# One wide comparison for the column marks, and attention with the greater exponent taken before a single exponential

## What was changed

The column of each edge is kept as 16-bit numbers, each twice, and the four comparisons of a granule (one for each row of 125 edges, against a per-partition scalar) become one comparison over 4 x 314 elements. In attention, with leaky_relu as the greater of z and 0.2z, the second score is taken out of the maximum: VectorE makes max(d0 + 0.8s, d1) of a tile in one instruction, two tiles ahead of the tile that it weighs, ScalarE takes one exponential of it in place with 0.2s as bias, and VectorE multiplies by the count as before. There are five buffers of 1250 for it in place of two of 2 x 1250. The first load of the second head's `d_bc` stands before the last of three pieces of the counts and `h`, where it stood behind it.

```diff
-        col_t = sb("col_t", [P, GT, NG], F32)
+        col_t = sb("col_t", [P, GT, NG, 2], F16)
-        cols = sb("cols", [P, SW], F16)
+        cols = sb("cols", [P, SW + 1], F16)
...
-                        for q in range(GT):
-                            at = bass.ds((m % MARKS) * GT + q, 1)
-                            last = dve.tensor_scalar(b1h[:, at, 0:SW], cols[:, :].unsqueeze(1), col_t[:, q, bass.ds(g, 1)], None,
-                                                     ALU.is_equal)
-                        last.then_inc(onehot_ready, 1)
+                        dve.tensor_tensor(b1h[:, bass.ds((m % MARKS) * GT, GT), :].rearrange("p q (c t) -> p q c t", t=2),
+                                          cols[:, :].rearrange("p (o c t) -> p o c t", o=1, t=2)
+                                          .broadcast_to([P, GT, (SW + 1) // 2, 2]),
+                                          col_t[:, :, bass.ds(g, 1), :].broadcast_to([P, GT, (SW + 1) // 2, 2]), ALU.is_equal
+                                          ).then_inc(onehot_ready, 1)
...
-                    dve.tensor_copy(src_score[:, l, :, :], turned[:, :, 0:H])
+                    dve.tensor_scalar(src_score[:, l, :, :], turned[:, :, 0:H], 1.0 - NEG_SLOPE, None, ALU.mult)
...
-    EB = 2
+    XB = 5
+    LEAD = 2
...
-                load_d(0, 1)
+                    if n == 1:
+                        load_d(0, 1)
...
-                        sp.wait_ge(e_made, g * (2 * NT) + (k * NT + NT))
+                        sp.wait_ge(x_made, g * (2 * NT) + (k * NT + NT))
...
-                    act.wait_ge(q_made, T + 1)
-                    act.activation(e[:, i % EB, 0, :], d_bc[:, k, 0, :], ACT.Exp, bias=src_flat[:, bass.ds(at, 1)])
-                    act.activation(e[:, i % EB, 1, :], d_bc[:, k, 1, :], ACT.Exp, bias=src_flat2[:, bass.ds(at, 1)]
-                                   ).then_inc(e_made, 1)
+                    act.wait_ge(x_made, T + 1)
+                    act.activation(x[:, i % XB, :], x[:, i % XB, :], ACT.Exp, bias=src_flat2[:, bass.ds(at, 1)]
+                                   ).then_inc(exped, 1)
...
+                def greater(g, k, i):
+                    T = (g * 2 + k) * NT + i
+                    at = (g // 2) * ((NT - 1) * H) + g * 2 + (k + 4 * i)
+                    if i == 0:
+                        dve.wait_ge(d_in[k], g * LANDED + LANDED)
+                    dve.wait_ge(q_made, T + 1)
+                    dve.scalar_tensor_tensor(out=x[:, i % XB, :], in0=d_bc[:, k, 0, :], scalar=src_flat[:, bass.ds(at, 1)],
+                                             in1=d_bc[:, k, 1, :], op0=ALU.add, op1=ALU.max).then_inc(x_made, 1)
...
-                def weigh(g, k, i):
+                def weigh(g, k, i, more):
...
+                    if i + LEAD < NT:
+                        greater(g, k, i + LEAD)
+                    elif more:
+                        greater(g + (k + 1) // 2, (k + 1) % 2, i + LEAD - NT)
                     T = (g * 2 + k) * NT + i
-                    dve.wait_ge(e_made, T + 1)
-                    dve.tensor_tensor(e[:, i % EB, 0, :], e[:, i % EB, 0, :], e[:, i % EB, 1, :], ALU.max
-                                      ).then_inc(greater, 1)
                     dve.wait_ge(q_used, T + 1)
-                    dve.wait_ge(greater, T + 1)
-                    dve.scalar_tensor_tensor(out=q[:, i % QB, :], in0=e[:, i % EB, 0, :], scalar=1.0,
+                    dve.wait_ge(exped, T + 1)
+                    dve.scalar_tensor_tensor(out=q[:, i % QB, :], in0=x[:, i % XB, :], scalar=1.0,
                                              in1=cntt[:, i, :], op0=ALU.min, op1=ALU.mult).then_inc(q_made, 1)
...
-                dve.sem_inc(q_made, EB)
+                dve.sem_inc(q_made, XB)
+                for i in range(LEAD):
+                    greater(0, 0, i)
```

More of the change, by code:

```diff
@@ L282, in _ @@
                                    pattern=[[-1, 128]], channel_multiplier=1).then_inc(ident_ready, 1)
-                pool.iota(cols[:, :], [[1, SW]], base=0, channel_multiplier=0, **opt).then_inc(iotas, 1)
+                pool.iota(cols[:, :], [[1, SW + 1]], base=0, channel_multiplier=0, **opt).then_inc(iotas, 1)
                 pool.iota(base[:, :], [[-BD * SQ, NB]], base=0, channel_multiplier=0, **opt).then_inc(iotas, 1)
@@ L458, in _ @@
                 dve.tensor_copy(key_t[:, :], ps_t[:, 0, 0:ET]).then_inc(keys_kept, 1)
-                step(dve.tensor_copy(col_t.rearrange("p q g -> p (q g)"), ps_t[:, 1, 0:ET]))
+                step(dve.tensor_copy(col_t.rearrange("p q g t -> p (q g) t"), ps_t[:, 1, 0:ET].unsqueeze(2).broadcast_to([P, ET, 2])))
                 dve.wait_ge(iotas, 6)
@@ L905, in attend @@
         d_bc = sb("at_d_bc", [P, 2, 2, N], F32)
-        e = sb("at_e", [P, EB, 2, N], F32)
+        x = sb("at_x", [P, XB, N], F32)
         q = sb("at_q", [P, QB, N], F32)
@@ L915, in attend @@
         d_in = [sem("at_d_in0"), sem("at_d_in1")]
-        e_made = sem("at_e_made")
-        greater = sem("at_greater")
+        x_made = sem("at_x_made")
+        exped = sem("at_exped")
         q_made = sem("at_q_made")
@@ L972, in exps @@
                 def exps(g, k, i):
-                    n = g * 2 + k
-                    T = n * NT + i
+                    T = (g * 2 + k) * NT + i
                     at = (g // 2) * ((NT - 1) * H) + g * 2 + (k + 4 * i)
-                    if i == 0:
-                        act.wait_ge(d_in[k], g * LANDED + LANDED)
-                    act.wait_ge(q_made, T + 1)
-                    act.activation(e[:, i % EB, 0, :], d_bc[:, k, 0, :], ACT.Exp, bias=src_flat[:, bass.ds(at, 1)])
-                    act.activation(e[:, i % EB, 1, :], d_bc[:, k, 1, :], ACT.Exp, bias=src_flat2[:, bass.ds(at, 1)]
-                                   ).then_inc(e_made, 1)
+                    act.wait_ge(x_made, T + 1)
+                    act.activation(x[:, i % XB, :], x[:, i % XB, :], ACT.Exp, bias=src_flat2[:, bass.ds(at, 1)]
+                                   ).then_inc(exped, 1)
                 def normalise(g, k):
@@ L991, in normalise @@
                         last.then_inc(agg_made, 1)
-                src_flat = src_score.rearrange("p l i h -> p (l i h)")
                 src_flat2 = src_score2.rearrange("p l i h -> p (l i h)")
@@ L1016, in _ @@
             def _(dve):
-                def weigh(g, k, i):
+                src_flat = src_score.rearrange("p l i h -> p (l i h)")
+                def greater(g, k, i):
+                    T = (g * 2 + k) * NT + i
+                    at = (g // 2) * ((NT - 1) * H) + g * 2 + (k + 4 * i)
[5 more added lines that the diff above has]
+                def weigh(g, k, i, more):
                     if isinstance(g, int) and g == 0 and k == 0:
@@ L1044, in head @@
                     for i in range(2, NT):
-                        weigh(g, k, i)
+                        weigh(g, k, i, more)
                     if more:
                         for i in range(2):
-                            weigh(g + (k + 1) // 2, (k + 1) % 2, i)
+                            weigh(g + (k + 1) // 2, (k + 1) % 2, i, True)
                     invert(g, k)
-                dve.sem_inc(q_made, EB)
+                dve.sem_inc(q_made, XB)
+                for i in range(LEAD):
+                    greater(0, 0, i)
                 for i in range(2):
-                    weigh(0, 0, i)
+                    weigh(0, 0, i, True)
                 head(0, 0, True)
@@ L1071, in two_heads @@
                                         pe.wait_ge(h_first_in[piece], LANDED)
-                            pe.wait_ge(q_made, n * NT + (i + 1 + EB))
+                            pe.wait_ge(q_made, n * NT + (i + 1 + XB))
                             at = (g // 2) * ((NT - 1) * H) + g * 2 + (k + 4 * i)
```

## What the kernel has to compute

```python
loops = jnp.arange(N); src = concatenate([edge_index[0], loops]); dst = concatenate([edge_index[1], loops])
def gat_conv(x, src, dst, W, a_src, a_dst, b):
    h = (x @ W).reshape(N, H, C)
    as_n = (h * a_src).sum(-1)
    ad_n = (h * a_dst).sum(-1)
    e = leaky_relu(as_n[src] + ad_n[dst], 0.2)
    m = segment_max(e, dst, num_segments=N)
    p = exp(e - m[dst])
    s = segment_sum(p, dst, num_segments=N)
    alpha = p / (s[dst] + 1e-16)
    out = segment_sum(alpha[:, :, None] * h[src], dst, num_segments=N)
    return out.reshape(N, H * C) + b
```

## Baseline

| what | value |
|---|---|
| median of 3 runs (lowest, highest) | 1862.37 us (1858.06, 1864.34) |
| profiled execution: time / span | 1861.47 us / 1859.8 us |
| busy over the span: TensorE, VectorE, ScalarE | 75%, 63%, 35% |
| attention, products on TensorE (first to last) | 669.2 to 1109.6 us, 402.2 us busy |
| attention, VectorE: maximum / product, mean of 120 | 1456 / 1462 ns |
| attention, ScalarE: each exponential, mean of 120 | 1352 and 1336 ns |
| marks: 476 column comparisons of 125x313 on VectorE | 112.1 us, mean 300 ns |
| marks: 476 products on TensorE | 116.1 us, mean 371 ns |

### Its profile

How to read it: one execution, slowest core, us unless ns; L and a number is a source line. 1 busy time by engine, 2 the same in 40 slices (tenths; PEclk the granted TensorE clock), 3 DMA queues, 4 the chain that set the end, 5 groups by cost and what they waited for, 6 DMA issues and landing times. The chain is left out here.

```text
span 1859.8 us, 25834 instructions
## 1 busy us (share of the span) xinstructions
PE 1399.7 (75%) x7830; PEld 1249.2 (67%) x7831; DVE 1166.9 (63%) x2202; ACT 647.2 (35%) x971; POOL 296.3 (16%) x267
## 2 busy tenths in 40 slices
PE   2779965186969939989999984899954175777775
PEld 1347733165858939989989984899952165777775
DVE  7877653459999838878878863332235793444342
ACT  2122322211111138788878863322213001232221
POOL 2000000236260000000000003000003103445454
PEclk9569965588989979999999996899976556988888
DMA  5000003532422299321221117511032122334421
GB/s 140 14 25 25 28 31 112 176 98 79 121 85 75 88 210 200 93 69 48 75 68 49 48 41 206 160 53 50 25 95 92 51 67 77 118 120 151 166 87 49
DMA packets 80209, 165.66 MB, mean 89 GB/s; under 512 B 17563, under 2 KB 45237, under 8 KB 78645
## 3 DMA queue, kind: packets, MB, share of 16 engines
q1 hardware_dynamic: 56391, 116.91, 22.1%
q10 hardware_dynamic: 16074, 24.86, 4.7%
q0 software_dynamic: 7680, 23.07, 3.9%
HBM read 127.14 MB, written 52.35 MB: 97 GB/s over the span
## 5 line engine op out<-in xcount | busy, mean ns | idle before, releaser
L1080 PE MATMUL at_acc<-at_h,at_q 125*125 (+1 forms) x2400 | 402.2, 330 | 56.3 <-DVE at_q L1028 44.1
L1080 PEld LDWEIGHTS at_acc<-at_h,at_q 125*125 125x125 f32 x2400 | 395.3, 189 | 63.3 <-issue 59.5
L803 DVE CUSTOM_DVE_ANT_0 pj_junk<-pj_as_bc,far 125x1250 bf16<-125x1250 f32 x120 | 220.3, 1898 | 20.4 <-DMA pj_as_bc<-as_dram 20.4
L1024 DVE TENSOR_TENSOR at_e<-at_e 125x1250 f32<-125x1250 f32 x120 | 174.7, 1456 | 86.7 <-ACT at_e L980 50.0
L979 ACT ACTIVATE at_e<-at_d_bc,src_score 125x1250 f32<-125x1250 f32 x120 | 162.3, 1352 | 63.7 <-DVE at_q L1028 56.0
L1028 DVE SCALAR_TENSOR_TENSOR at_q<-at_e,at_cntt 125x1250 f32<-125x1250 f32 x120 | 175.4, 1462 | 12.5
L980 ACT ACTIVATE at_e<-at_d_bc,src_score 125x1250 f32<-125x1250 f32 x120 | 160.4, 1336 | 0.0
L326 PE MATMUL ps_c<-b1h,a1h 125*128 x476 | 116.1, 371 | 28.9 <-DVE b1h L478 17.4
L1890 PE MATMUL ex_ps<-ex_xg_hi,ex_w_hi 128*128 128x256 f32 x270 | 82.9, 307 | 41.6 <-DVE ex_xg_lo L1763 41.6
L1132 POOL TENSOR_TENSOR mx_w_lo<-mx_w,mx_w_hi 128x768 fp32r<-128x768 f32 x9 | 18.1, 2021 | 594.4 <-ACT mx_w_hi L1180 594.4
L478 DVE TENSOR_SCALAR b1h<-cols,col_t 125x313 f16 x476 | 112.1, 300 | 0.7 <-issue 0.7
(11 more groups left out here) (285 smaller groups left out, 2596.5 us busy)
## 6 DMA issues: line engine op xcount, KB each, us to landing
ex_w<-in_w_dram SPq DMA_DIRECT2D x16, 1152.0 KB, 5.7
at_d_bc<-dd_dram SPq DMA_DIRECT2D x12, 1093.8 KB
h_dram<-pj_ht ACTq DMA_DIRECT2D x30, 337.8 KB
agg_dram<-at_agg SPq DMA_DIRECT2D x12, 840.0 KB
mx_a_in<-agg_dram ACTq DMA_DIRECT2D x30, 336.0 KB
pj_w<-in_W_dram SPq DMA_DIRECT2D x18, 384.0 KB, 4.6
mx_w<-in_W_out_dram SPq DMA_DIRECT2D x18, 384.0 KB, 3.7
at_h<-h_dram SPq DMA_DIRECT2D x2, 3377.5 KB
```

What stands on the lines that cost most here:

```text
L803: dve.tensor_tensor_reduce(out=junk[:, j % 2, :], in0=as_bc[:, h % 2, :], in1=far[:, j, :], scale=1.0, scalar=-3e38, op0=ALU.add, op1=ALU.max,
L1024: dve.tensor_tensor(e[:, i % EB, 0, :], e[:, i % EB, 0, :], e[:, i % EB, 1, :], ALU.max).then_inc(greater, 1)
L1080: last = pe.matmul(acc[:, b, o * CH:(o + 1) * CH], q[:, i % QB, j * P:(j + 1) * P], hs, start=(i == 0 and o == 0), stop=(i == NT - 1), ski ...
```

## Expected

The prediction took TensorE to be nearly the bound in attention, idle at changes of heads, and VectorE to pace with it early in the marks. 1862 - 22 (attention) - 7 (marks) = 1833 us, range 1820 to 1849.

## Measured

The edit saved 1.5% of the run time.

| | before | after |
|---|---|---|
| median (lowest to highest), 5 runs each | 1863.83 us (1858.06 to 1866.18) | 1833.97 us (1827.28 to 1837.34) |
| profiled execution: time / span | 1861.47 / 1859.8 us | 1827.28 / 1825.6 us |
| last product of the marks starts | 294.9 us | 289.0 us |
| attention, first to last product starts | 669.2 to 1109.6 us (440.4) | 662.3 to 1078.6 us (416.3) |
| from there to the end of the span | 750.2 us | 747.0 us |

The ratio is 0.9846, 95% interval 0.982 to 0.9873: 29.9 us or 1.5% less between the medians, clear of the scatter. The two traces differ by 34.2 us: 5.9 us up to the end of the marks, 24.1 us in attention, 1.0 us in the projections between them, and 3.2 us behind attention, where the change does nothing; the profiled execution after was the fastest of its five.

A forecast was written before the change was run, and what follows sets the result against it.

The forecast's parts named there:

- 22 us from attention: Attention's changes of heads: nearly all of 27 us of TensorE idle time can go, 22 us counted.
- 7 us from the marks: Marks: the wide comparison saves 15 us of VectorE over 119 granules, of which 7 us counted.
- TensorE is nearly the bound: Attention, 850 to 950 us: TensorE busy 93.14 of 100 us, VectorE 82.94.
- 2.5 us of idle time at a change of heads: Attention: TensorE's 6.86 us left of 100 make 2.5 us idle per head of 36.7 us.
- The banks that came free late: Change of heads: 1.3 us of TensorE's idle time put down to VectorE coming late to the old head's sums.
- the 5 us kept back: Attention: 22 us counted of 27 us, as the banks may still be late.
- Two VectorE passes per tile, so about 2.94 us: Attention: the change keeps two VectorE passes per tile, about 2.94 us, under TensorE's 3.35 us.
- the shorter way behind the normalisation: Change of heads: only one exponential and one product left behind the normalisation, 2.86 us less.
- 0.36 us of issue: Marks: issue time said to lie before each granule, beside 0.94 us for four comparisons.
- The rival that was named: Marks: comparison at the 32-bit rate, 1.47 us, adds 37 us; with half attention's gain lost, 1888 us; slower 0.05.

## Review

### Why the prediction was right

The forecast was 1833 us, by 22 us from attention and 7 us from the marks (the 0/1 matrices made of the edges); the measured medians are 1863.83 and 1833.97 us, with about 24 and 5 us. The direction, the sum and both parts hold. Some of its terms were nevertheless other than they were put.

**The main cause is the loop of VectorE and ScalarE over a change of heads.** VectorE inverts the sums of a head, ScalarE normalises five banks, ScalarE makes what exponentials of the next tile are left (two before, one after), VectorE multiplies that tile and nine more by their counts, and arrives at the next sums. Before, this loop took 35.47 us per head, longer than TensorE's own 32.66 us, and it set the pace; after, it would take 31.74 us (an estimate: 5.07 us to the first multiplication and 26.67 us from there) and waits 0.92 us per head for TensorE. That is 35.47 - 32.66 = 2.81 us per head in the steady part. Over all eleven changes of heads TensorE was idle for 24.8 us before and not at all after, and its busy time in attention fell by 5.1 us, from 401.9 to 396.8 us: together 29.9 us in the traces. (The first change cost only 0.61 us of idle time; the second, in the stretch of the loads, 3.47 us.) Two extra exponentials at the one tile behind the normalisation brought the loop to 33.98 us and cost 14.0 us of attention; six extra exponentials per head at other tiles cost 0.0 us. What lies behind the normalisation counts, and ScalarE's total work does not. No run put VectorE's maximum alone back behind the normalisation; what it is worth is read from the timelines.

**"TensorE is nearly the bound", with 2.5 us of idle time at a change of heads.** That was close to what could be had, 2.81 us, though it was worked out with 36.7 us per head, an average that holds the waits of the first head; a head in the steady part took 35.47 us. But the engine that set the pace was not the busiest one. TensorE was busy 93% of that stretch, VectorE 83% and ScalarE 81%, and the two less busy ones held it up by waiting for each other. TensorE's timeline of one head before:

```profile
862.60 6.79 PE L1080 MATMUL at_acc<-at_h,at_q 125*125 x40 [1.08 <-ACT at_agg L989]
870.60 26.39 PE L1080 MATMUL at_acc<-at_h,at_q 125*125 x160 [1.21 <-DVE at_q L1028]
```

and of almost eleven heads after, without a gap:

```profile
719.76 359.17 PE L1091 MATMUL at_acc<-at_h,at_q 125*125 125x193 f32 x2198
```

2.29 us of the 2.81 (1.08 and 1.21) was idle time in the trace; about 0.5 us more is busy time: 200 products take 6.79 + 26.39 = 33.18 us in two pieces, and 32.68 us when TensorE has no gap (359.17 us for 2198).

**The banks that came free late.** The prediction put 1.3 us per head down to VectorE coming late to the sums, and kept 5 us back because that might go on. The first half is shown: before, between 760 and 1060 us, VectorE waited for TensorE's sums never and TensorE waited 8.8 us for normalised banks, 1.1 us per head; after, VectorE waits 18.3 us for the sums and TensorE not at all. The second half did not happen: all of it went.

**What it left out: the start.** The sum of attention, 22 against 24.1 us, came out close by luck: a loss that was not foreseen took the place of the 5 us kept back. In the first head TensorE waits 19.46 us for the second and third of three pieces of the counts, where it waited 13.64 us, since the second head's rows now go ahead of the last piece. Of the 29.9 us won at the changes of heads that leaves 29.9 - 5.8 = 24.1 us, by which attention got shorter. The order of these two loads is not what bounds this stretch, though. With the load of the second head's rows put back behind the last piece, VectorE's wait for that piece was 7.2 us shorter, and the kernel took 1834.17 us, against 1833.97 us. The third head's rows follow 7.7 MB of h of the later layers (2 x (3377.5 + 392.0) KB) in the same queue and could be used at 738 us with the load put back and at 739 us with it early. Between 655 and 740 us that queue's packets took as much time as 16 engines have:

```profile
q1 hardware_dynamic: 6784, 18.53, 101.4%
```

(the changed kernel's view of DMA in that window: packets, MB, share of 16 engines). Whether another order of h and the rows would gain was not tried.

**"Two VectorE passes per tile, so about 2.94 us".** They take 2.80 us, though one of them got longer (1514 ns against 1456). Before, the multiplication by the counts read what the maximum had just written and started 1.56 us after it; now it starts 1.43 us after a pass that it does not read. Over a head that is 27.82 - 26.67 = 1.15 us of the loop's 3.73 us; the shorter way behind the normalisation, 7.65 - 5.07 = 2.58 us where 2.86 was forecast, is the rest. Without the 1.15 us the loop would still be 32.89 us by this sum, just above TensorE's 32.66.

**The marks.** The comparison of 1256 elements of 16 bits was put at 0.81 us from the ratio to a pass over 32-bit elements, and takes 0.804 us. Of the 15 us that 119 granules (one wide comparison each) save on VectorE, 7 were counted; with the old comparison put back alone the kernel took 1839.23 us, so they are worth 5.3 us by the medians, and 3.5 to 4.9 us by the length of the marks in the traces. The reason for the small share is that TensorE became what a granule waits for. The prediction took 0.36 us of issue to lie before each granule. VectorE's waits at the first pass of a granule, up to the first dense product (total us, times, longest us), before:

```profile
DVE a1h L472 <- issue: 13.2, 30, 0.6
...
DVE a1h L472 <- PE ps_c L326: 4.9, 9, 0.7
```

and after:

```profile
DVE a1h L472 <- PE ps_c L326: 22.1, 20, 3.9
```

The idle time for which the trace shows no releaser ("issue") is gone with the four comparisons (with them put back it was 12.0 us again), and VectorE's waits for TensorE's use of the mark buffers went from 4.9 to 22.1 us. So a granule's start-to-start time fell only from 1.70 to about 1.63 us. TensorE itself needs about 1.62 us there: 1.23 us for a granule's four products and some 0.4 us of idle time, mostly with nothing in the trace that it waits for.

On the rate, a fixed time has to be taken off first: 1256 against 512 elements of 16 bits are 744 more in 383 ns, 1.94 per ns, which leaves 157 ns of the 421 ns for 512; with the same 157 ns, an estimate, 1250 elements of 32 bits in 1456 ns go at 0.96 per ns. That agrees with the Trainium skill, "VectorE: DVE Perf Modes", section "The perf-mode tier table", by which `tensor_tensor` goes at twice the rate for bf16 elements as for fp32 ones; the elements here are fp16.

The rival that was named, the comparison at the 32-bit rate, did not happen: 0.804 us and not 1.47.

### What to carry to other kernels

Where a busy engine shows the same small gap once per outer step, add up the loop of the other engines over that step, with the waits that they have for each other; if it comes to the step's length without one wait for the busy engine, that loop is the bound, at whatever shares. Then only what stands on the loop counts: here two exponentials per head on it cost 14 us, and six beside it nothing. At the start of a stage whose loads fill one queue, moving one load changed who waits first, and hardly when the last of them was there (738 or 739 us).

### What the runs showed of the hardware that was not expected

A pass on VectorE that reads what the pass before it wrote, with a semaphore between them, started 0.10 us after the end of that pass (1.56 us from start to start, at 1.46 us each), and one that does not depend on it started 0.08 us before its end (1.38 us). The Trainium skill, "VectorE: DVE Perf Modes", section "The DRAIN you can't avoid", reports for eight `tensor_copy` passes that a semaphore after each costs nothing extra. Here every pass carries a semaphore, and the pair whose second pass reads the first and waits for it starts 0.18 us further apart than the other, so that result does not carry over to such a pair. In the changed kernel an unrelated pass lies between the two, and it is 2.80 us from one tile to the next in place of 2.94 us, with 120 tiles in attention.

TensorE's products ran at 163.4 ns each in the 359 us without a gap and at 165.9 ns on average in the stretch with two gaps per head (33.18 us for 200), gaps left out: an engine's busy time falls a little when its gaps close (401.9 to 396.8 us in attention). The excess is about 0.25 us for each stretch between gaps, for 40 products (6.79 us) as for 160 (26.39 us).
